# Adding unread matrix products to TensorE's queue around attention 1 in a two-layer transformer kernel

## The diff under test

Two helpers issue `k` products of 128 rows by 256 columns in bf16, whose results nobody reads; calls with `k = 3` are put between the calls of TensorE's list from the last values of attention 0 to the end of the body. `keep_streaming` writes to the half of `OT` that attention 1 fills only in the next body, after the last read of attention 0's output; `stream_early` writes to `MB` at a time when it holds nothing. A body has 5 calls of `stream_early` and 24 of `keep_streaming`, 87 products in all. The helper `warm`, which nothing called, is gone.

```diff
-            def warm(k):
-
+            def keep_streaming(n, k):
+
+                pe.wait_ge(at["a0", "on_ready"], count(n))
                 for _ in range(k):
-                    mm(MX[:, 1, BLK:BLK + P], identb[:], causalT[:], start=True, stop=True, skip_group_check=True)
+                    mm(OT[:, T:2 * T], identb[:], identb[:, None, :].to_broadcast([P, 2, P]), start=False, stop=True,
+                       skip_group_check=True)
+
+            def stream_early(n, k):
+
+                pe.wait_ge(x_ready[3], count(n))
+                for _ in range(k):
+                    mm(MB[:, 0:T], identb[:], identb[:, None, :].to_broadcast([P, 2, P]), start=True, stop=True,
+                       skip_group_check=True)
...
                     values("a0", a0, 3)
+                if active(t1):
+                    stream_early(t1, 3)
                 if active(a1):
                     scores1(a1, par, 1)
...
                     turn_normalised("a0", a0)
+                    keep_streaming(a0, 3)
                     project("a0", a0)
+                    keep_streaming(a0, 3)
                 if active(a1):
                     scores1(a1, par, 3)
+                if active(a0):
+                    keep_streaming(a0, 3)
...
                 if active(nx):
                     turn_max(nx)
+                if active(a0):
+                    keep_streaming(a0, 3)
                 if active(a1):
                     values("a1", a1, 1)
+                if active(a0):
+                    keep_streaming(a0, 3)
                 if active(t1):
                     f1_gate(t1)
+                if active(a0):
+                    keep_streaming(a0, 3)
                 if active(f1):
                     f1_project(f1)
                 if active(a0):
+                    keep_streaming(a0, 3)
                     gates(a0, 0)
+                    keep_streaming(a0, 3)
```

More of the change, by code:

```diff
@@ L754, in body @@
                     values("a0", a0, 3)
+                if active(t1):
+                    stream_early(t1, 3)
                 if active(a1):
                     scores1(a1, par, 1)
+                if active(t1):
+                    stream_early(t1, 3)
                 if active(nx):
                     max_pair(nx, odd, 2)
+                if active(t1):
+                    stream_early(t1, 3)
                 if active(a0):
                     turn_out("a0", a0)
+                if active(t1):
+                    stream_early(t1, 3)
                 if active(a1):
                     scores1(a1, par, 2)
+                if active(t1):
+                    stream_early(t1, 3)
                 if active(a0):
                     turn_normalised("a0", a0)
+                    keep_streaming(a0, 3)
                     project("a0", a0)
+                    keep_streaming(a0, 3)
                 if active(a1):
                     scores1(a1, par, 3)
+                if active(a0):
+                    keep_streaming(a0, 3)
                 if active(nx):
                     max_pair(nx, odd, 3)
+                if active(a0):
+                    keep_streaming(a0, 3)
+                if active(nx):
                     make_v("a0", nx, odd)
+                if active(a0):
+                    keep_streaming(a0, 3)
                 if active(a1):
                     scores1(a1, par, 4)
+                if active(a0):
+                    keep_streaming(a0, 3)
                 if active(nx):
                     max_pair(nx, odd, 4)
+                if active(a0):
+                    keep_streaming(a0, 3)
                 if active(t1):
                     turn_x(3, t1, MB)
+                if active(a0):
+                    keep_streaming(a0, 3)
                 if active(nx):
                     max_pair(nx, odd, 5)
+                if active(a0):
+                    keep_streaming(a0, 3)
                 if active(a1):
                     scores1(a1, par, 5)
+                if active(a0):
+                    keep_streaming(a0, 3)
                 if active(nx):
                     max_pair(nx, odd, 6)
+                if active(a0):
+                    keep_streaming(a0, 3)
                 if active(a1):
@@ L789, in body @@
                 if active(a0):
+                    keep_streaming(a0, 3)
                     route(a0)
+                    keep_streaming(a0, 3)
                 if active(a1):
                     scores1(a1, par, 6)
+                if active(a0):
+                    keep_streaming(a0, 3)
+                if active(a1):
                     scores1(a1, par, 7)
+                if active(a0):
+                    keep_streaming(a0, 3)
                 if active(f1):
                     f1_turn(f1, 0)
+                if active(a0):
+                    keep_streaming(a0, 3)
+                if active(f1):
                     f1_turn(f1, 1)
+                if active(a0):
+                    keep_streaming(a0, 3)
                 if active(nx):
                     turn_max(nx)
+                if active(a0):
+                    keep_streaming(a0, 3)
                 if active(a1):
                     values("a1", a1, 1)
+                if active(a0):
+                    keep_streaming(a0, 3)
                 if active(t1):
                     f1_gate(t1)
+                if active(a0):
+                    keep_streaming(a0, 3)
                 if active(f1):
```

## What the kernel has to compute

```python
x = x + _L0_attn_ref(_layernorm(x), ...)   # attention 0: 16 heads of 8, causal softmax, projection
x = x + _L0_ffn_ref(_layernorm(x), ...)    # 8 gated experts of width 128, weighted by a router
x = x + _L1_attn_ref(_layernorm(x), ...)   # attention 1:
    scores = einsum(Q, K) * scale - alibi_slopes * abs(distance)    # masked above the diagonal
    s = scores / (abs(scores) + 1.0)
    p = ((s + 1.0) * 0.5) ** power[0]
    probs = p / (p.sum(-1) + EPS);  out = (probs @ V) @ Wo.T
x = x + _L1_ffn_ref(_layernorm(x), ...)    # gated layer of width 352, FP4-quantised operands
```

## Where the time went without the edit

| | |
|---|---|
| median time | 1925.53 us |
| profiled execution, its own time | 1928.93 us |
| profiled execution, span | 1927.2 us |
| TensorE busy (matmul) | 1566.5 us, 81% |
| VectorE busy | 1397.5 us, 73% |
| ScalarE busy | 1392.5 us, 72% |
| GpSimd busy | 808.9 us, 42% |
| mean granted TensorE clock | 0.785 of full |

### Profiler output for the unedited kernel

The page is one execution under the profiler, slowest core; times in us unless marked ns, Lnnn a source line. Parts: engine busy times, 40 slices in busy tenths (PEclk is TensorE's granted clock), DMA queues, the critical chain, the costliest instruction groups (busy, mean ns, idle before and its releaser), DMA issues. The chain is left out here.

```text
span 1927.2 us, 42365 instructions
## 1 busy us (share of the span) xinstructions
PE 1566.5 (81%) x13837; PEld 1048.5 (54%) x13837; DVE 1397.5 (73%) x3592; ACT 1392.5 (72%) x2061; POOL 808.9 (42%) x1029
## 2 busy tenths in 40 slices
PE   1577888888888989888888998888889898887544
PEld 0255556555556666555556665555566665554322
DVE  6355677777877877777877777778778777776544
ACT  3236777788777777887777777887777778777662
POOL 3033345444444445445444454444444454344311
PEclk9977788777778887777788877777788877787766
DMA  3122222222122212212222221221222222211100
GB/s 90 42 70 75 75 66 69 67 64 69 52 76 77 75 63 66 66 63 58 71 76 77 68 67 65 65 69 52 76 77 75 62 66 68 62 39 38 50 28 9
DMA packets 106569, 122.44 MB, mean 64 GB/s; under 512 B 20420, under 2 KB 89700, under 8 KB 102408
## 3 DMA queue, kind: packets, MB, share of 16 engines
q1 hardware_dynamic: 106504, 121.62, 20.6%
HBM read 90.79 MB, written 29.62 MB: 62 GB/s over the span
## 5 line engine op out<-in xcount | busy, mean ns | idle before, releaser
L847 ACT ACTIVATE work<-sc 128x768 f32<-128x768 f32 x256 | 208.0, 812 | 212.0 <-PE sc L543 212.0
L1178 DVE SCALAR_TENSOR_TENSOR work<-sc,work 128x768 f32<-128x768 f32 x256 | 241.8, 954 | 136.0 <-ACT work L862 105.7
L1147 DVE TENSOR_REDUCE mx<-max_scores 128x6 f32<-128x768 f32 x256 | 243.9, 953 | 86.6 <-PE max_scores L511 85.0
L1521 POOL TENSOR_TENSOR work<-work,wts_all 128x512 f32<-128x512 f32 x128 | 220.0, 1738 | 203.5 <-DVE work L1270 202.0
L581 PE MATMUL ot<-work,V_a 128*32 128x256 f32 (+1 forms) x4096 | 256.1, 381 | 35.2 <-POOL work L1499 34.7
L1499 POOL TENSOR_SCALAR_AFFINE_SELECT work<-work 128x512 f32<-128x512 f32 x256 | 162.9, 642 | 280.1 <-ACT work L867 279.7
L854 ACT ACTIVATE work<-sc,mhalf 128x768 f32<-128x768 f32 x256 | 227.9, 890 | 43.7 <-PE sc L543 42.5
L862 ACT ACTIVATE work<-work 128x768 f32<-128x768 f32 x256 | 215.7, 843 | 8.2
L860 ACT ACTIVATE work<-work 128x768 f32<-128x768 f32 x256 | 215.8, 843 | 3.1
L867 ACT ACTIVATE work<-work 128x768 f32<-128x768 f32 x256 | 213.7, 836 | 0.0
L581 PEld LDWEIGHTS ot<-work,V_a 128*32 128x32 f32 x4096 | 123.2, 122 | 145.6 <-issue 111.6
(11 more groups left out here) (193 smaller groups left out, 3626.2 us busy)
## 6 DMA issues: line engine op xcount, KB each, us to landing
wts_all<-wts_dram SPq DMA_DIRECT2D x32, 1024.0 KB, 4.9
parts_a<-qkp_a SPq DMA_DIRECT2D x128, 192.0 KB, 2.1
QS_a<-parts_a SPq DMA_DIRECT2D x128, 96.0 KB
KS_a<-parts_a SPq DMA_DIRECT2D x128, 96.0 KB
QS_a<-parts_a SPq DMA_DIRECT2D x128, 64.0 KB
KS_a<-parts_a SPq DMA_DIRECT2D x128, 64.0 KB
x_in<-in_x SPq DMA_DIRECT2D x32, 128.0 KB, 2.2
QS_a<-parts_a SPq DMA_DIRECT2D x128, 32.0 KB
```

The lines of the kernel that those rows point to most:

```text
L847: A(PT["a0"][p % RING0][:], SC[1][:, :, 0:BLK], ACT.Exp, scale=DH ** -0.5).then_inc(at["a0", "p_exp"], 1)
L1147: V_.tensor_reduce(mx3[:, 2 * p:2 * p + 2, :], MX[:, :, 0:BLK].rearrange("p j (b k) -> p j b k", k=P), AX.X, ALU.max).then_inc(s_max_read, 1)
L1178: V_.scalar_tensor_tensor(PT["a1"][p % RING1][:], SC[(p + 1) % 2][:, :, 0:BLK], 0.5, rcp[p % RRING][:], ALU.max, ALU.mult).then_inc(s_g, 1)
L1521: G.tensor_tensor(z, z, wts_all[:, :, 2 * u:2 * u + 2].rearrange("p t e -> p e t"), ALU.mult).then_inc(s_weighed, 1)
```

## On the chip

The kernel now needs 2.3% less time.

| | before | after |
|---|---|---|
| median time | 1925.51 us | 1881.76 us (1880.81 to 1882.94) |
| ratio to before, 95% interval | | 0.9772 [0.9755, 0.9789] |
| span of the profiled execution | 1927.2 us | 1879.1 us |
| mean granted clock | 0.785 | 0.972 |
| TensorE instructions (matmul) | 13837 | 16621 |

The kernel is 44 us faster. From the profile page of the kernel after: engine totals, and the granted clock in tenths over 40 slices, which no longer dips in the loop.

What follows compares the result with a forecast made beforehand. The prediction had TensorE pace one half of each 54 us body, ScalarE the other. Net 1.2 us plus up to 0.2 us, taken as 1.3 us, times some 30 bodies gave 39 us: 1886 us, range 1840 to 1940 us.

Steps and rivals of the forecast that it cites:

- The clock would hold: In the half where ScalarE leads, unread products keep TensorE's clock from falling from 1.00 to 0.50; conditional in the forecast.
- The call of three costs 0.33 us: Each call of three 256-column products takes about 0.33 us at full clock, all 87 products 9.6 us a body.
- TensorE's last chain: At a body's end: gate product gives back 1.37 us, values and projections 1.1 us, four calls cost 1.3; net 1.2 us.
- ScalarE's two waits for this chain: ScalarE's waits for TensorE at a body's end, 0.50 and 1.37 us; the net 1.2 us was to fall on them.
- Faster transposes in the middle give 0.2 us: Earlier in the half that ScalarE leads, faster transposes may give it 0.2 us, less what unread products ahead cost.
- The sum: Over the whole kernel, 1.3 us gained a body times some 30 bodies: 39 us.
- The way to the other side: Clock falls in gaps, calls cost 0.66 us each; 1 us lost a body, 1956 us; chance of slower 0.24.

## Afterwards

### Why the prediction was right in direction and size, and where its terms were off

The main cause of the 44 us: the columns of the unread products hold TensorE's granted clock at 1.00 through the half of a body in which ScalarE leads. Work that ScalarE waits for then takes about half as long, and in the profiled execution the four waits of ScalarE for TensorE that changed fell by 46.8 us together, of the 48.1 us by which its span fell. Between 262 and 1700 us the granted clock was 1.00 on the mean, 0.79 before. With the very same calls but products of 4 columns the clock fell again (mean 0.80) and the kernel took 1946.76 us, 20 us more than the kernel before beside it (1927.11 us) and 65 us more than with 256 columns. The Trainium skill, "TensorE: Matmul & The Clock Gate", section "What's actually happening", has the low clock as the default state and activity as what releases it; these clocks of 0.80 and 1.00 agree with it.

Point by point:

- **The clock would hold.** Right: it stood at 1.00 where it had been 0.50. In one body, the gaps in which it used to fall show TensorE busy for 1.22 and 1.62 of 2 us, against 0.77 and 0.88 before. A single window can be as thin as 0.94 of 2 us (1076 to 1078 us) and the clock still stay at 1.00.
- **The call of three costs 0.33 us.** Right: 0.33 us at the end of the body. The Trainium skill, "TensorE: Matmul & The Clock Gate", section "Back-to-back issue gap", has N / 2.4 + 2.5 ns for an isolated matmul at full clock; an estimate from that is 109 ns for 256 columns and 0.33 us for three, and the trace agrees.
- **TensorE's last chain, from the values to the up product at the end of a body, gives a net 1.2 us.** Right for TensorE: the gate product took 1.35 instead of 2.72 us, the values 0.86 instead of 1.51 us, the projections 1.50 instead of 2.01 us, and the chain 9.44 instead of 10.60 us, so 1.16 us net of four calls. The step that failed is the next one, that all of it falls on ScalarE's two waits for this chain. They shrank by 0.50 and 0.25 us, 0.75 us of the 1.87 us. The chain also started 0.29 us later against ScalarE's table load (4.15 us ahead of it, 4.44 us before), with unread products directly ahead of it. From ScalarE's table load for Silu, near the end of the body, to the first Abs of the next half that it leads, a body gained 0.87 us.
- **Faster transposes in the middle give 0.2 us.** Wrong by a factor of four, and this is the mis-sized term: the stretch from the first Abs to the table load gave 0.84 us a body. ScalarE had waited there 0.53 us for a transpose and 0.59 us for the router's product in each body, at half clock. Both waits went, against a new one of 0.28 us. Over the whole execution the router's wait alone fell from 20.5 to 3.2 us. These waits could be read in the trace before; the forecast looked only at the two at the body's end.
- **The sum.** 1.3 us a body times 30, 39 us, stands against 43.75 us measured. That it came so near is partly luck. The end of the body was put 0.3 us too high and the middle 0.6 us too low, so most bodies gained 1.7 us (54.6 to 52.9 us from table load to table load). But fewer than 30 gained that much: the first 25 steps gave 38.9 us and the last six, where the pipeline drains, 3.4 us, in all 1.36 us a step.
- **The way to the other side**, a clock that falls all the same, was tried by leaving out the seven calls in the first gaps: the clock fell for some 6 to 7 us a body and the kernel took 1909.98 us, still faster than before. As foretold, a queue without gaps raised the clock again (0.50 to 1.00 within the body).

What the calls cost where the clock does not need them: without the last five calls of a body the clock between 262 and 1700 us stayed at 1.00 and the kernel took 1866.82 us, 15 us less than the change as made. Most bodies gained 0.9 us; part was given back to waits for the DMA of query and key rows (9.8 us in the first 25 bodies instead of 1.5 us) and, in the profiled execution, to a start slower by 7.2 us. That execution took 4.9 us more than the median; why it started late is open.

### What to carry to other kernels

Where another engine leads and TensorE runs thin at 0.50, look for that engine's waits for TensorE in the whole low-clock stretch, the short ones too: each may shrink when the clock holds, and here the middle of a body gave as much (0.84 us) as its end (0.87 us). Put unread products with real width into the gaps, where seven calls were worth 28 us here, and leave them out where TensorE has work back to back: there five calls a body cost 15 us, and the clock stayed up without them. To tell the clock from the reordering, run the same calls with narrow products.

### What was not expected of the hardware

- Issuing tiny products does not hold the clock. With 87 products of 4 columns a body and their weight loads, TensorE counted as busy for 1.33, 1.19 and 0.83 of 2 us in the gaps, and the clock fell from 1.00 to 0.50. The profile gives each of the narrow products about 173 ns of busy time and each of 256 columns about 275 ns, so its busy share says little about how many columns pass.
- The clock need not fall or stay the same way in every body. With one product a call, the mean clock of a body lay between 0.87 and 0.97, bodies took mostly 51.6 to 54.2 us, and the runs spread from 1878.23 to 1897.52 us, where three a call gave 1880.81 to 1882.94 us.
- A narrow product is not free: 87 of 4 columns a body, with their calls and waits, made the kernel 1.0% slower (1946.76 against 1927.11 us).
